# Self attention units with unscaled probabilities, and the experts' products spread over five places

## The chip, the cores and the metric

One Trainium2 chip. The program runs on 8 cores, each with its own queries; no core sends anything to another. The metric is the time of the slowest core on the device, in microseconds. Every row below is of core 3, the slowest core of the profiled execution.

## The reference

Six residual blocks follow one another on x (4 x 512 x 256): self attention with a capped linear bias, cross attention over a context of 1601 tokens with a mask, a low-rank mixture of 8 experts, a second self attention (over the batch axis, since the reference reads x as sequence first), a second cross attention (16 heads, no mask), and a mixture of 8 experts of which two are gated per token. What the change touches:

```python
x = x + _L0_attn_ref(_layernorm(x), ...)     # 16 heads of 16: the "units"
x = x + _L0_xattn_ref(_layernorm(x), ctx_768, mask_BxS2_bk0, ...)
x = x + _L0_ffn_ref(_layernorm(x), ...)
x = x + _L1_attn_ref(_layernorm(x), ...)     # the second self attention
x = x + _L1_xattn_ref(_layernorm(x), ctx_768, ...)
x = x + _L1_ffn_ref(_layernorm(x), ...)      # uses the experts
...
scores = einsum('bhqd,bhkd->bhqk', q, k) * D ** (-0.5) + bias
out = einsum('bhqk,bhkd->bhqd', softmax(scores), v)     # first self attention
...
for e in range(E):                                      # E = 8, hidden 1024
    h = xt @ w_in[e].T
    y = y + gates[:, e:e + 1] * (h @ w_out[e].T)
```

There is no function between the two matrices of an expert, so the kernel forms the 256 x 256 product of w_in and w_out of each expert once, early, and applies it to the tokens at the end.

## The kernel before, in words

The program is a row of stages, each closed by a barrier of all engines. Inside a stage every engine has its own queue in program order, and semaphores tie them: `wait_ge` holds the queue of that engine. Nothing is scheduled for the writer; the order of the work is that of the code. The core's 256 tokens (64 queries of 4 batches) are in X, in two tiles of 128 rows; the first self attention and the first cross attention also carry 4 summary tokens in a third tile.

Most products take operands in the type fp32r, split into a high part (a copy by ScalarE) and a low part (the rest, by VectorE or GpSimd), and add three products: high-high, low-high, high-low. A product with plain fp32 operands needs no split and is recorded as two passes.

**The unit stage** (`self_units`, before from 61.9 to 187.7 us) does the first self attention. A unit is 128 rows of probabilities: two heads of 64 queries against 512 keys. There are 32 units and unit 0, which holds the summary tokens. Slot s treats units 2s-1 and 2s; four units with the same batch and half of the channels make a group, 8 groups in all. In a slot TensorE's queue holds: `scores(s)`; value products of an earlier group (`values`, six products of 512 columns; in slots 2 and 3 `token_values`, 24 products of 256 columns each); then for each unit of the slot before `turn`, four transposes of its probabilities, and `expert`, twelve products. VectorE's `least` adds the bias and finds the maximum, ScalarE's `exponent` takes the exponential with its sum, VectorE's `weigh` multiplies by the inverse of the sum into PR, and after the transposes ScalarE's `lift` and VectorE's `lower` write the high and low parts PH and PL. Value products multiply a whole group's heads at once, so the wanted parts lie on a diagonal of the result; `mask` and `pick` on VectorE take them out. The experts' weights come in halves (`first`, `second`, double buffered, 1 MB a half); ScalarE raises them and GpSimd lowers them into FS and SS. A finished expert goes through `take_expert` and wep to the DRAM tensor `we`, from which the last stage reads it.

**The query stages** (`cross_queries`, three of them: 195 to 223, 506 to 532, 708 to 725) build the projected queries of a cross attention. 4 jobs "q" and 16 others (a, c) go round the 8 PSUM banks; ScalarE takes the high part of each result and VectorE the low part. In the first two, SP also brings the first context block in parts (`raw_in`), which ScalarE, VectorE and GpSimd split.

**The second self attention** (`attention1`, 468 to 501) is short: plain fp32 projections of four batches on TensorE, then a chain of small VectorE steps with one exponential of ScalarE for each of batches 1 to 3, one transpose of A for each batch, AT lifted by ScalarE, a projection, and X.

## Time and profile before

| | us |
|---|---|
| median of 3 runs | 929.13 |
| lowest and highest | 929.07, 945.21 |
| profiled execution, whole | 927.93 |
| span of its slowest core (core 3) | 926.2 |
| spans of the cores | 910.6 to 926.2 |
| TensorE busy, share of the span | 771.0, 83% |
| VectorE, ScalarE, GpSimd busy | 529.1, 475.6, 291.4 |

A busy time is a sum over stages with different limits, so it tells only which engine to look at first. In the timelines below a row stands for several instructions in a row of the same form: start, length of the whole row, engine, line, operation, output and inputs, how many, and in brackets how long the engine was idle ahead of it and what released it. A length of a product includes its passage through the array, so the time that one product costs is the distance between starts. In the windows "PEclk" is the granted clock of TensorE: 1.00 is 2.4 GHz and 0.50 is 1.2 GHz, the two levels; between them both occurred.

### The profile page before, as it was taken

To read this page: it belongs to the slowest core of one execution; us is meant where nothing else is said; L and a number is where in the kernel's file an instruction comes from. 1 tells how busy PE (TensorE), PEld (TensorE's weight loads), DVE (VectorE), ACT (ScalarE), POOL (GpSimd) and SP (SyncE) were. 2 spreads that over 40 slices of the span, in tenths; PEclk is the share of its full clock that TensorE was granted. 3 is DMA by queue.
4 is the path that set the end of the run, shared out by engine and by line. 5 is a ranking of instruction groups with operands and counts; after the bars stand their busy time and mean duration, and the time that the engine had idled before them with its cause. 6 is when DMAs were issued, how large, how long until landed. Compare 5 with 4: busy or idle time off the path is not lost. (4 is left out here: it accounts for less than half of the span.)

```text
span 926.2 us, 13942 instructions; the slowest of 8 cores (910.6 to 926.2 us)
## 1 busy us (share of the span) xinstructions
PE 771.0 (83%) x4910; PEld 704.5 (76%) x4910; DVE 529.1 (57%) x1298; ACT 475.6 (51%) x913; POOL 291.4 (31%) x173
## 2 busy tenths in 40 slices
PE   1699999835999999997462489999996699999957
PEld 1678888634989898985331489999986699999955
DVE  5637888745455556553554536565654456566544
ACT  3445777335747475451111655766653466565531
POOL 0765978234515151000301532433320143241000
PEclk9799999966999999997775679999997799999987
DMA  8015577153212110000402432213103131212030
GB/s 238 2 19 158 165 223 228 46 167 127 90 38 65 64 56 1 2 1 1 136 1 73 150 106 93 87 42 122 61 4 96 72 118 58 81 56 73 21 92 12
DMA packets 42958, 75.09 MB, mean 81 GB/s; under 512 B 3973, under 2 KB 32138, under 8 KB 42890
## 3 DMA queue, kind: packets, MB, share of 16 engines
q1 hardware_dynamic: 42890, 74.21, 25.8%
q8 instruction: 40, 0.66, 0.3%
q14 instruction: 28, 0.23, 0.1%
HBM read 69.74 MB, written 4.46 MB: 80 GB/s over the span
## 5 line engine op out<-in xcount | busy, mean ns | idle before, releaser
L1086 PE MATMUL banks<-NA,TH 128*128 128x384 f32 (+2 forms) x676 | 200.8, 364 | 0.0
L1087 PE MATMUL banks<-NA,TL 128*128 128x192 f32 (+2 forms) x676 | 170.4, 252 | 0.0
L1191 DVE TENSOR_TENSOR TL<-banks,TH 128x512 fp32r<-128x512 f32 (+1 forms) x208 | 115.0, 554 | 72.1 <-ACT TH L1131 71.7
L1131 ACT ACTIVATE TH<-banks 128x512 fp32r<-128x512 f32 (+1 forms) x208 | 101.0, 490 | 98.6 <-PE banks L1072 97.5
L1161 ACT ACTIVATE PR<-banks,mneg 128x804 f32<-128x804 f32 (+1 forms) x104 | 96.1, 929 | 90.0 <-DVE mneg L1228 90.0
L1086 PEld LDWEIGHTS banks<-NA,TH 128*128 128x128 f32 (+2 forms) x676 | 122.0, 180 | 6.5 <-issue 1.3
L1087 PEld LDWEIGHTS banks<-NA,TL 128*128 128x128 f32 (+2 forms) x676 | 124.1, 184 | 0.2
L1196 DVE TENSOR_REDUCE mx<-banks 128x2 f32<-128x804 f32 (+1 forms) x104 | 102.4, 985 | 25.0 <-PE banks L1057 24.9
L1057 PE MATMUL banks<-DM,QD 65*128 65x402 f32 (+1 forms) x208 | 92.2, 443 | 26.1 <-PEq L97 19.1
L1072 PE MATMUL banks<-ident,PR 128*128 128x128 f32 (+2 forms) x676 | 107.0, 271 | 4.5 <-DVE TL L1191 2.0
L1072 PEld LDWEIGHTS banks<-ident,PR 128*128 128x128 f32 (+2 forms) x676 | 83.7, 142 | 18.0 <-issue 9.6
L796 POOL TENSOR_TENSOR NA<-raw_in,NA 128x1344 fp32r<-128x1344 f32 (+1 forms) x20 | 57.9, 2893 | 104.4 <-ACT NA L775 104.4
L784 POOL TENSOR_TENSOR BL<-raw_in,A 128x1608 fp32r<-128x1608 f32 x10 | 36.5, 3650 | 168.6 <-ACT A L768 168.6
L1204 DVE COPY OT<-banks 64x64 f32<-64x64 f32 x48 | 10.4, 216 | 116.3 <-PE banks L1105 116.3
L1057 PE MATMUL banks<-A,QA 128*128 128x402 f32 (+1 forms) x208 | 75.2, 362 | 0.0
L1057 PE MATMUL banks<-A,QL 128*128 128x402 f32 (+1 forms) x208 | 74.7, 359 | 0.0
L1057 PE MATMUL banks<-CM,QC 128*128 128x402 f32 (+1 forms) x208 | 74.2, 357 | 0.0
L1057 PE MATMUL banks<-BL,QA 128*128 128x402 f32 (+1 forms) x208 | 74.1, 356 | 0.0
L1057 PEld LDWEIGHTS banks<-DM,QD 65*128 65x128 f32 (+1 forms) x208 | 39.9, 192 | 28.0 <-issue 19.7
L482 PE MATMUL banks<-SS,FS 128*128 128x256 f32 x384 | 54.9, 294 | 0.0
L482 PEld LDWEIGHTS banks<-SS,FS 128*128 128x128 f32 x384 | 49.3, 196 | 0.0
L392 POOL TENSOR_TENSOR FS<-first,FS 128x1024 fp32r<-128x1024 f32 x16 | 38.4, 2400 | 29.7 <-ACT FS L547 29.6
(254 smaller groups left out, 1558.6 us busy)
## 6 DMA issues: line engine op xcount, KB each, us to landing
raw_in<-in_ctxA SPq DMA_DIRECT2D x12, 804.0 KB, 4.5
raw_in<-in_ctxC SPq DMA_DIRECT2D x12, 804.0 KB, 4.3
first<-in_w_in SPq DMA_DIRECT2D x16, 512.0 KB, 5.9
second<-in_w_out1T SPq DMA_DIRECT2D x16, 512.0 KB, 7.1
raw_in<-in_ctxN SPq DMA_DIRECT2D x12, 672.0 KB, 4.0
raw_in<-in_ctxN SPq DMA_DIRECT2D x12, 576.0 KB, 3.8
we<-wep SPq DMA_DIRECT2D x16, 256.0 KB, 7.7
NA<-we SPq DMA_DIRECT2D x16, 256.0 KB, 4.3
```

The lines of the kernel that those rows point to most:

```text
L392: pool.tensor_tensor(FS[:, h % 2, 1, :, :], first[:, h % 2, :, :], raw(FS[:, h % 2, 0, :, :]), ALU.subtract).then_inc(e_low1, 1)
L482: last = pe.matmul(EB[:, m * C:(m + 1) * C], FS[:, h % 2, u, k, m * P:(m + 1) * P], SS[:, h % 2, v, k, :], start=(i == 0 and m == 0 and k ...
L784: ins = pool.tensor_tensor(g["BL"][:, s, :], x[:, 0, :], raw(g["A"][:, s, :]), ALU.subtract)
L796: ins = pool.tensor_tensor(low, src, raw(high), ALU.subtract)
L1057: last = pe.matmul(bank[c][0:r, 0:CH], x, k, start=(i == 0), stop=(i == len(parts) - 1))
L1072: last = pe.transpose(J[0:k, o:o + r], PR[0:r, n % 2, t * P:t * P + k], ident[0:r, 0:r])
L1086: pe.matmul(J[0:r, 0:2 * CC], TH[0:k, t * r:(t + 1) * r], NA[0:k, b % 2, t, :], start=(t == 0), stop=False)
L1087: last = pe.matmul(J[0:r, 0:CC], TL[0:k, t * r:(t + 1) * r], NA[0:k, b % 2, t, 0:CC], start=False, stop=(t == KT - 1))
L1131: act.activation(TH[0:k, t0 * r:t1 * r], TB[i % 2][0:k, 0:(t1 - t0) * r], ACT.Copy).then_inc(high, 1)
L1161: act.activation(PR[0:r, n % 2, 2 * hf * CH:2 * (hf + 1) * CH].rearrange("p (c k) -> p c k", c=2), SBK[0:r, 2 * hf:2 * hf + 2, 0:CH], ACT. ...
L1191: dve.tensor_tensor(TL[0:k, t0 * r:t1 * r], TB[i % 2][0:k, 0:(t1 - t0) * r], raw(TH[0:k, t0 * r:t1 * r]), ALU.subtract).then_inc(low, 1)
L1196: dve.tensor_reduce(mx[0:r, n % 2, 2 * hf:2 * hf + 2], SBK[0:r, 2 * hf:2 * hf + 2, 0:CH], AX.X, ALU.min).then_inc(mx_done, 1)
```

## The change

It does these things at once.

1. In the unit stage the probabilities go unscaled through transposes and value products. ScalarE writes the exponential straight into PR; `weigh` is gone. Value products are made per unit instead of per group: the unit's transposed probabilities are the weights, and the 32 value channels of its two heads the moving operand, high and low side by side (64 columns), then 32 columns for the low part of the probabilities. The sums of a group's four units are inverted in one step (`invert`), spread by GpSimd (`weights`), and multiplied into the group's result (`gather`); one product with a constant matrix (`fold_heads`) turns the result, and ScalarE's `pick` takes it out of a bank that held scores.
2. Expert products are plain fp32, straight from the loaded weights. No engine splits them.
3. Experts 0 to 2 stay in the unit stage (slots 3 to 8). Experts 3 to 5 go one to each query stage, half ahead of the jobs and half behind the four q jobs, with bank 7 taken for it, so that the jobs go round seven banks. Experts 6 and 7 go to the second self attention, loaded in the norm ahead of the first mixture.

The core of the diff:

```diff
 # self_units, TensorE
-                        pe.wait_ge(weighed, 1 if s == 2 else 2 * s - 3)
+                        pe.wait_ge(exped, 1 if s == 2 else 2 * s - 3)
+                    if s >= 6 and s % 2 == 0:
+                        pe.wait_ge(picked, (s - 4) // 2)
...
-                            last = pe.matmul(OB[:, :], (VH, VL)[u][:, b * NT + t, m * P:(m + 1) * P], (PH, PL)[v][:, n % 2, t, :],
-                                             start=(t == 0 and i == 0), stop=(t == NT - 1 and i == 2))
+                    for t in range(NT):
+                        pe.matmul(sums_of_units[:, i, :, :], PH[:, k % 4, t, :], V[:, :, b * NT + t, heads], start=(t == 0), stop=False)
+                        last = pe.matmul(sums_of_units[:, i, 0, :], PL[:, k % 4, t, :], V[:, 0, b * NT + t, heads], start=False, stop=(t == NT - 1))
+                    last.then_inc(used, 1)
+
+                def fold_heads(n):
+                    pe.wait_ge(z_ready, n + 1)
+                    pe.matmul(folded(n), Z[:, :, :].rearrange("p u c -> p (u c)"), fold[:, :], start=True, stop=True).then_inc(fold_ready, 1)
...
+                    if w == 0:
+                        pe.wait_ge(masked, 2)
...
-                        for n, (u, v) in enumerate(PRODUCTS):
-                            last = pe.matmul(EB[:, m * C:(m + 1) * C], FS[:, h % 2, u, k, m * P:(m + 1) * P], SS[:, h % 2, v, k, :],
+                        last = pe.matmul(EB[:, m * C:(m + 1) * C], first[:, h % 2, k, m * P:(m + 1) * P], second[:, h % 2, k, :],
...
                     for i in range(2):
+                        if i < len(units(s - 2)) and s >= 3:
+                            values(units(s - 2)[i])
                         if i < len(units(s - 1)):
                             turn(units(s - 1)[i])
-                        if s < SLOTS:
-                            expert(2 * (s - 1) + i)
+                        if i == 1 and s >= 5 and s % 2 == 1:
+                            fold_heads((s - 5) // 2)
+                        if s >= 3 and quarters < 2 * HALVES:
+                            expert(quarters)
+                            quarters += 1
 # self_units, ScalarE
-                    act.activation(J[:, :], J[:, :], ACT.Exp, bias=mneg[:, j:j + 1], scale=-1.0, accum_out=sums[:, j:j + 1]).then_inc(exped, 1)
+                    act.activation(PR[:, k % 4, :], J[:, :], ACT.Exp, bias=mneg[:, j:j + 1], scale=-1.0, accum_out=sum_of(k)).then_inc(exped, 1)
...
+                        if i < len(units(s - 1)):
+                            lift(units(s - 1)[i])
+                        if i == 1 and s >= 5 and s % 2 == 1:
+                            pick((s - 5) // 2)
+                        if i < len(units(s)):
+                            exponent(units(s)[i])
 # cross_queries: SP, TensorE, ScalarE
+                sp.wait_ge(x_ready, 1)
+                self.load_next(sp)
+                for v, done in enumerate((x_high, x_low)):
+                    sp.wait_ge(done, 1)
+                    sp.dma_start(self.we[hosted, v], raw(wep[:, v, :]).rearrange("p (k n) -> p k n", k=CK)).then_inc(we_out, 16)
+                sp.wait_ge(we_out, 32)
...
+                pe.wait_ge(self.xb_in, 32 * turns)
+                expert(0, KP2)
                 for i, (kind, p, h) in enumerate(jobs):
-                    J = bank[i % 8][:, 0:tok]
+                    J = bank[i % 7][:, 0:tok]
...
+                    if i == PAIRS:
+                        expert(KP2, KF).then_inc(x_ready, 1)
...
+                    if i == PAIRS + 4:
+                        act.wait_ge(x_ready, 1)
+                        act.activation(wep[:, 0, :], bank[7][:, :], ACT.Copy).then_inc(x_high, 1)
 # attention1, TensorE (behind the projections, ahead of the transposes of A)
+                for i in range(ME):
+                    pe.wait_ge(self.mid_in[i], 32)
+                    if i >= 1:
+                        pe.wait_ge(e_out, i)
+                    for k in range(KF):
+                        for m in range(CK):
+                            last = pe.matmul(bank[5][:, m * C:(m + 1) * C], self.ef[:, i, k, m * P:(m + 1) * P], self.es[:, i, k, :],
+                                             start=(k == 0 and m == 0), stop=(k == KF - 1), skip_group_check=True)
+                    last.then_inc(e_done, 1)
```

How the instructions stand on the engines, at two places. The first is TensorE's queue in a late slot of the unit stage. KH, KL are the split keys, QZ the queries, PR the probabilities, PH and PL their transposed parts, VH, VL (now V) the values, SS and FS the split expert weights. Before:

```order
L429 MATMUL banks<-KH,QZ 128x512 x4
L429 MATMUL banks<-KL,QZ 128x512 x2
L455 MATMUL banks<-PH,VH 128x512
L455 MATMUL banks<-PH,VL 128x512
L455 MATMUL banks<-PL,VH 128x512
...
L439 MATMUL banks<-ident,PR 128x128 x4
L482 MATMUL banks<-SS,FS 128x256 x12
```

Now, the end of one slot and the start of the next, where no expert is left:

```order
L469 MATMUL banks<-V,PL 128x32
L454 MATMUL banks<-ident,PR 128x128 x4
L475 MATMUL banks<-fold,Z 128x64
L444 MATMUL banks<-KH,QZ 128x512 x4
L444 MATMUL banks<-KL,QZ 128x512 x2
L468 MATMUL banks<-V,PH 128x64
```

Six wide value products in a slot have become sixteen of 64 and 32 columns, the expert rows between the transposes are gone here, and every second slot ends in the fold, with the next scores behind it.

The second place is ScalarE's queue in the second self attention. sc holds the scores, ex and wep the finished expert, AT the turned result. Before:

```order
L1474 ACT_TABLE_LOAD
L1474 ACTIVATE sc<-sc 128x16
L1474 ACTIVATE sc<-sc 128x24
L1474 ACTIVATE sc<-sc 128x32
L1477 ACTIVATE AT<-banks 128x256 x2
```

Now:

```order
L1557 ACTIVATE sc<-sc 128x32
L1562 ACTIVATE ex<-banks 128x512
L1566 ACTIVATE wep<-ex 128x512
L1562 ACTIVATE ex<-banks 128x512
L1566 ACTIVATE wep<-ex 128x512
L1569 ACTIVATE AT<-banks 128x256 x2
```

Both experts' copies stand between the last exponential and the lift of AT.

## Rows read from the trace of the kernel before

**Rows 1.** Windows by stage: busy of PE, PEld, DVE, ACT, POOL; clock, DMA, GB/s.
```profile
72.00:174.00 102.00, 101.39 (x728) 88.96 (x727) 84.55 (x185) 71.36 (x133) 73.37 (x44) 0.98 0.56 173
...
195.00:223.00 28.00, 11.57 (x72) 10.80 (x72) 16.69 (x42) 16.72 (x46) 18.18 (x13) 0.62 0.50 150
...
468.00:501.00 33.00, 19.00 (x44) 10.59 (x44) 18.52 (x50) 2.62 (x6) 1.45 (x2) 0.66 0.00 1
506.00:532.00 26.00, 10.90 (x72) 10.28 (x73) 12.87 (x26) 15.85 (x31) 16.06 (x11) 0.63 0.55 174
708.00:725.00 17.00, 9.45 (x72) 8.94 (x72) 11.40 (x25) 9.58 (x25) 1.83 (x2) 0.78 0.24 70
```

**Rows 2.** Timeline of TensorE, one slot of the unit stage.
```profile
142.37 0.74 PE L429 MATMUL banks<-KH,QZ 32*128 32x512 f32 x4
...
143.27 0.50 PE L455 MATMUL banks<-PH,VH 128*128 128x512 f32 x1
...
144.77 0.60 PE L439 MATMUL banks<-ident,PR 128*128 128x128 f32 x4
145.12 1.67 PE L482 MATMUL banks<-SS,FS 128*128 128x256 f32 x12
...
148.60 0.51 PE L429 MATMUL banks<-KH,QZ 32*128 32x512 f32 x2
```

**Rows 3.** Timeline of TensorE, narrow products and plain fp32 products.
```profile
425.39 2.69 PE L1105 MATMUL banks<-UT,WV 128*128 128x32 f32 x20 [0.54 <-DVE UT L1243]
...
455.74 3.72 PE L1388 MATMUL banks<-wb,mid 128*128 128x256 f32 x16 [1.92 <-DVE mid L1417]
```

**Rows 4.** Windows around changes of the granted clock.
```profile
72.40:75.80 3.40, 3.40 (x18) 3.40 (x18) 3.33 (x10) 1.94 (x5) 0.00 (x0) 0.50 0.69 181
423.90:427.40 3.50, 2.96 (x25) 2.80 (x25) 0.62 (x3) 0.18 (x1) 0.00 (x0) 0.99 0.00 0
427.40:429.50 2.10, 0.69 (x4) 0.58 (x3) 1.27 (x8) 0.00 (x0) 0.00 (x0) 0.50 0.00 0
475.10:482.80 7.70, 7.68 (x24) 4.18 (x22) 4.00 (x12) 0.00 (x0) 0.00 (x0) 1.00 0.01 2
707.30:710.70 3.40, 0.34 (x2) 0.34 (x3) 1.62 (x2) 2.00 (x2) 1.86 (x2) 0.99 0.48 121
905.60:909.10 3.50, 3.45 (x17) 3.45 (x17) 0.00 (x0) 1.09 (x1) 0.00 (x0) 0.50 0.00 0
```

**Rows 5.** Timeline, lift on ScalarE and lower on VectorE.
```profile
73.84 0.60 ACT L534 ACTIVATE PH<-banks 128x512 fp32r<-128x512 f32 x1
...
75.29 0.68 DVE L607 TENSOR_TENSOR PL<-banks,PH 128x512 fp32r<-128x512 f32 x1
```

**Rows 6.** Timeline, slot 3 and the end of the unit stage.
```profile
84.46 0.73 PE L429 MATMUL banks<-KH,QZ 32*128 32x512 f32 x4
...
183.30 0.69 DVE L614 TENSOR_TENSOR small<-banks,own 128x512 f32<-128x512 f32 x1 [2.75 <-PE banks L455]
...
187.27 0.42 DVE L675 TENSOR_TENSOR X<-banks,X 128x256 f32<-128x256 f32 x1 [0.47 <-PE banks L496]
```

**Rows 7.** Timeline of ScalarE and VectorE, second self attention.
```profile
492.41 0.23 ACT L1474 ACTIVATE sc<-sc 128x32 f32<-128x32 f32 x1 [3.83 <-DVE sc L1515]
...
500.23 0.42 DVE L1527 TENSOR_TENSOR X<-banks,X 128x256 f32<-128x256 f32 x1 [1.18 <-PE banks L1467]
```

**Rows 8.** Timeline of the query stages, and DMA windows 450 to 452.
```profile
222.60 0.47 DVE L949 TENSOR_TENSOR QD<-banks,QC 64x256 fp32r<-64x256 f32 x2
...
517.37 3.83 SPq L840 DMA_DIRECT2D raw_in<-in_ctxN  x2
...
525.03 6.12 POOL L868 TENSOR_TENSOR NA<-raw_in,NA 128x1344 fp32r<-128x1344 f32 x2 [2.71 <-ACT NA L930]
...
714.92 3.27 PE L889 MATMUL banks<-qT,WK 64*128 64x256 f32 x36
...
450.00:452.00 2.00, 2.00 (x7) 1.65 (x7) 1.53 (x7) 0.23 (x1) 0.00 (x0) 0.69 0.92 281
```

More of the change, by code:

```diff
@@ L34 @@
 KP2 = KF // 2
-NW0 = 8
+NW0 = 10
+UE = 3
+ME = 2
+IN_UNITS, IN_QUERIES, IN_MIDDLE = range(UE), range(UE, E1 - ME), range(E1 - ME, E1)
 EPS = 1e-5
@@ L406, in _ @@
                             pool.tensor_tensor(X[:, t, :], X[:, t, :], bo[:, :], ALU.add).then_inc(x_based, 1)
-                for h in range(2 * GROUPS - 2, HALVES):
-                    lower(h)
+                    weights(n - 2)
+                weights(GROUPS - 2)
+                weights(GROUPS - 1)
             @block.tensor
@@ L576, in _ @@
                         act.activation(WO[:, 0, :, :], wout[:, :, :], ACT.Copy).then_inc(wo_high, 1)
-                    for k in units(s):
-                        exponent(k)
-                    for k in units(s - 1):
-                        lift(k)
-                    if s == 14:
+                    if s >= 5 and s % 2 == 1:
+                        lift_sums((s - 5) // 2)
+                    if s >= 5 and s % 2 == 1 and (s - 5) // 2 < UE:
+                        take_expert((s - 5) // 2)
+                    for i in range(2):
+                        if i < len(units(s - 1)):
[4 more added lines that the diff above has]
+                            exponent(units(s)[i])
+                    if s == 12:
                         raise_out(0)
+                lift_sums(GROUPS - 1)
                 raise_out(2)
+                pick(GROUPS - 1)
                 raise_out(1)
@@ L617, in pick, with lower @@
-                def pick(n):
-                    b, m = divmod(n, CK)
-                    dve.wait_ge(masked, out_turn[n] + 1)
-                    dve.tensor_reduce(AT[:, m, b * QN:(b + 1) * QN], diag[:, :, :].rearrange("p h q -> p q h"), AX.X, ALU.add).then_inc(picked, 1)
+                def lower(k):
+                    dve.wait_ge(high, k + 1)
+                    if k >= 4:
+                        dve.wait_ge(used, 2 if k == 4 else k - 2)
+                    dve.tensor_tensor(PL[:, k % 4, :, :], TB[k % 2][:, :].rearrange("p (t q) -> p t q", t=NT), raw(PH[:, k % 4, :, :]), ALU.subtract).then_inc(low, 1)
```

316 lines of the change are left out of this document (178 added, 138 removed).

## Prediction

> Letters for the parts of a slot: S the scores of its two units, V value products, T the transposes of one unit, E expert products. All times are of core 3's profiled execution.
>
> **What bounds the kernel now.** First the table by stage [rows 1]: in the unit stage TensorE is busy 101.4 of 102 us at a granted clock of 0.98, so this stage is TensorE's. The three query stages (195 to 223, 506 to 532, 708 to 725) and the second self attention (468 to 501) have TensorE busy 11.6 of 28, 10.9 of 26, 9.5 of 17 and 19.0 of 33 us: mostly something else ends them. The profile's chain of waits follows only the last stage, so each stage is read by itself. Next one slot of the unit stage on TensorE [rows 2]: S takes 0.90 us, V 1.50 (six products of 512 columns), then T and E twice over 3.83 (T 0.35, so E 3.1 of it), together 6.23. The sixteen slots are alike but for the token products in slots 2 and 3. ScalarE and VectorE work 71 and 85 of the 102 us and end nothing. Then the rows that price narrow products and plain fp32 products [rows 3], and the stretches that show when the clock is at 2.4 GHz and when at 1.2 [rows 4].
>
> **The unit stage, step by step.** Removed: five of eight experts, and in the three that stay the split into high and low parts (ScalarE's, GpSimd's), the scaling of the probabilities on VectorE, the mask and pick of a group. On TensorE all of the old E goes, 16 x 3.1 = 50 us.
>
> Added on TensorE. An expert product is now plain fp32, recorded as two passes; sixteen passes of 256 columns take 3.72 us [rows 3], 0.22 each. A quarter is eight passes, 1.76 us, and slots 3 to 8 have two: 3.5 us a slot, 21 in all. The value products are now 16 a slot with 64 or 32 moving columns, each with new 128-column weights. The nearest row is the product with 32 columns and new weights: 20 in 2.69 us at the full clock [rows 3], at most 0.13 each; at the low clock 17 narrow ones fill 3.45 us [rows 4], 0.21 each, of which half is 0.107. I take 0.112, so V is 1.8 us a slot where it was 1.5. Fewer columns buy nothing, since weights are the price.
>
> Head. The first T no longer waits for VectorE's scaling. But slots 1 and 2 have no E to fill with, and the 48 token products wait for transpose, lift (0.60) and lower (0.68) [rows 5]; they then take 5.6 us at the full clock, and part of this place was at the low clock already (72.4 to 75.8, [rows 4]), +2.3. Slot 3, before at 84.46 [rows 6], starts at 82.5.
>
> Slots 3 to 8. S 1.0, V 1.8, T 0.9, E 3.5, changes of kind and the fold 0.2: 7.4. Six are 44.4, and 1.3 once for the token masks ahead of the first expert: 128.2. The loads of the halves (1 MB in a slot) have 7.4 us where they had 6.2, so I cost them at nothing.
>
> Slots 9 to 16, without an expert. At the full clock S 1.0, V 1.8, T 0.9, changes 0.2: 3.9. In odd slots the fold comes last, and the next S waits for ScalarE's pick behind the lift (0.60): 1.05 more. A pair is 8.85 where it was 12.5.
>
> **The clock in these slots.** The stretch 423.9 to 427.4 is the nearest thing to them: TensorE busy 2.96 of 3.5 us with 32-column products and tiny transposes, at 0.99, and the next one, from 427.4, is at 0.50. From 905.6 to 909.1 it is busy throughout with products whose weights are the price, and the clock stays at 0.50; the wide fp32 products of 475.1 to 482.8 run at 1.00 [rows 4]. So busy time alone did not hold or raise the clock. The new slots lie between: transposes, which stream as much as they load, beside narrow V and an S that uses 32 rows. A pair has 1 us idle as well. I take it that the clock falls to 1.2 GHz about one slot after the last expert and stays there, because at 1.2 GHz V is an even larger share (3.4 of 6.9).
>
> The Trainium skill ("TensorE: Matmul & The Clock Gate", Part 1: The HAM clock gate) says that the clock is gated to half when the engine has been idle and passed in full when it has been busy. By that rule the slots, busy nine tenths, stay at 2.4 GHz and the sum ends in the first rival below; the row that ends at 427.4 speaks against it.
>
> At 1.2 GHz: S 1.7, V 16 x 0.213 = 3.4, T 1.7, changes 0.1, together 6.9; an odd slot 8.05 with fold and the rest of the wait. Four pairs 59.8, less 3.1 for the first slot at the full clock: 56.7, and slot 16 ends at 184.9. Behind it the summary product (0.8), V, T and fold of the last units (5.6), V of the very last two (3.4): 194.7. Then lift, add, multiply, fold, pick, bias, lower, project, add: 7.5 at this clock (before, the same place took 4.4, from 183.3 to 187.7, with mask and pick). End 202.2 against 187.7 [rows 6]: **+14.5**. At the full clock the same steps give 128.2 + 35.4 + 5.9 + 5.6 = 175.1: -12.6.
>
> **The second self attention: +7.5.** The first expert follows the projections at 482.8, 32 passes x 0.22 = 7.0, and sits under VectorE's chain. The second must wait until ScalarE empties the bank, and ScalarE has that copy behind its last exponential at 492.41 [rows 7]: start 493.3. TensorE idles 3.5 us ahead of it, so some of it is at 1.2 GHz: 7.0 to 12, I take 9.7, end 503. The transposes of A stand behind it; then ScalarE's two copies (0.6 each), AT 0.7, the projection 1.9 (warmer than before), X 0.6: 508.0 against 500.65. The write of the low part ends at about 508.3. Bounds +4.5 to +11.
>
> **The query stages.** The first half of a hosted expert runs while TensorE would wait for weights, and warms it: nothing. The second half, 16 passes, 3.5 us, stands between q and the other jobs.
> First stage: ScalarE is late anyway because of the context load, so 0.7 of it shows, then 0.6 and 0.7 for the two copies, and the DMA: the next expert (2.1 MB) queues behind the context parts, and both writes of the finished one behind that. At the 280 GB/s of a full queue [rows 8] this ends at 224.5 against 223.1. I take +3, with 1.3 to 6 for the rate and VectorE's longer queue.
> Second stage: the context parts are issued from 517.37 to 521.2, GpSimd ended the stage at 531.15 [rows 8]. Now 0.6 + 2.1 + 0.5 MB from 521.2 at 280 GB/s is 11.4, with 2 to start and land 535: +3.8, bounds +2 to +7.
> Third stage: no load, but nothing to hide behind. The other jobs started at 714.92 [rows 8]; now both halves and q from 708 are 3.5 + 2.9 + 3.5 = 9.9 at the full clock, which this core had from 707.3 to 710.7 [rows 4], so 717.9 to 720. With the copies +4.2, bounds +3 to +6.
> The four loads added in the norm ahead of the first mixture take 2 us of SP, which delay VectorE there, but GpSimd, waiting for weights already queued, ends that stage: nothing, at most +1. Together the hosts cost 7.5 + 3 + 3.8 + 4.2 = **+18.5** (12 to 28).
>
> **Sum.** 14.5 + 18.5 = +33.0 on the profiled execution's 927.9 (span 926.2 and 1.7 around it), or 962.1 from the median of 929.1, which lies 1.2 above it. Own range of this case 950 to 974: the clock may come back for a slot or fall two slots later (3 us a slot), and the hosts' bounds.
>
> **Rivals.**
> 1. The clock holds in slots 9 to 16. For it: busy nine tenths, no long idle. Against: the stretch that ended at 427.4. Then -12.6 + 18.5 = +5.9: **935** (928 to 945), not slower by what can be told. It decides at the granted clock after about 134 us: 2.4 GHz there, and the stage is under 115 us.
> 2. The hosts are nearly hidden and the clock holds: the second expert of the attention starts earlier than I work out, the transfers land sooner. -12.6 + 6 : **922**. Against: ScalarE's order puts the copy behind the third exponential whatever TensorE does.
> 3. The clock also drops in the slots with experts or in the head, and the expert passes double for part of them: 3.5 us a slot for three slots: **975** (970 to 985). Against: fp32 passes of 256 columns held the full clock in the stretch from 475.1.
> 4. The change doesn't shorten V's chain but lengthens another: ScalarE or VectorE ends the bare slots. They have 2.9 and 3.0 us of work in 3.9; against, and at 1.2 GHz it would not be seen.
>
> **How the numbers follow.** Forecast case 0.68, rival 1 0.20, rival 2 0.04, rival 3 0.08, rival 4 inside the first two. The predicted time is the forecast case's, 962. What a measurement of this kernel can tell from no change is 2%, 18.6 us: 910.5 and 947.7. Faster needs rival 2 with more than it has: 0.03. Same: rivals 1 and 2, and a tail of the forecast case: 0.27. Slower: 0.70. The range 932 to 974 leaves out part of rivals 1 to 3.
>
> **What would show it.** In the new profile: TensorE's granted clock at 0.5 in the last third of the unit stage, slots of 7 to 8 us there (3.9 to 5 if I am wrong), 7.4 us in slots 3 to 8; narrow V products 0.11 us apart at the full clock and 0.21 at the low; unit stage 140 us against 126; in the attention the second expert from about 25 us after the stage's start and the stage at 40 us; query stages 31, 28 and 21 us. The forecast is wrong first of all if the clock holds, or if the weights of the narrow products load under other work.

## The result and the profile after

The changed kernel takes 983.3 us (median of 5 runs, 978.4 to 1006.3) where the kernel before takes 929.1: the ratio is 1.058, 95% interval 1.055 to 1.061. The direction was forecast; the 962 was 21 us short, and 983.3 lies outside the range. The profiled execution took 980.2 us, its slowest core, 0, has a span of 978.4. In some executions of either kernel one half of the chip shows a lower granted clock and the time is some per cent longer (1006.3 and 945.2 are such), and the ratios compare the others.

First the table by stage of the changed kernel, core 0, columns as in [rows 1]: the unit stage, the first query stage, the norm ahead of the first mixture, that mixture, the second self attention, the second and the third query stage.

```profile
62.70:209.50 146.80, 133.82 (x690) 115.28 (x690) 57.63 (x142) 49.96 (x126) 9.85 (x23) 0.71 0.19 57
216.90:244.90 28.00, 18.82 (x104) 16.10 (x104) 17.29 (x43) 17.32 (x47) 18.71 (x13) 0.74 0.76 237
...
461.70:488.40 26.70, 1.54 (x6) 1.15 (x6) 3.35 (x12) 1.98 (x3) 0.00 (x0) 0.52 0.80 183
488.40:505.00 16.60, 12.21 (x50) 9.37 (x50) 11.28 (x24) 1.51 (x2) 7.49 (x8) 0.75 0.47 150
510.40:551.00 40.60, 32.86 (x108) 23.44 (x108) 18.56 (x50) 4.84 (x10) 4.06 (x4) 0.83 0.07 26
556.50:584.90 28.40, 19.22 (x104) 16.35 (x104) 16.27 (x27) 16.58 (x31) 16.31 (x10) 0.74 0.72 228
...
757.40:779.70 22.30, 16.47 (x105) 14.38 (x105) 12.01 (x26) 10.42 (x26) 1.80 (x1) 0.86 0.26 78
```

Two rows stand out. In the unit stage the mean clock is 0.71 where [rows 1] have 0.98. And in the norm ahead of the mixture, 26.7 us long, no engine works for more than 3.4 us. Since cores differ, these are the medians over all eight cores of each profiled execution, from the start of a stage to the start of the next one:

| stage | before | after | change | forecast |
|---|---|---|---|---|
| units (first to last instruction) | 125.9 | 144.2 (135.9 to 146.7) | +18.3 | +14.5 |
| norm ahead of the mixture | 6.1 | 22.0 (16.6 to 26.7) | +15.9 | 0 |
| first mixture | 16.2 | 17.2 | +1.0 | 0 |
| second self attention | 32.8 | 40.4 | +7.6 | +7.5 |
| query stages 1, 2, 3 | 25.8, 23.6, 17.4 | 28.7, 28.5, 22.1 | +2.9, +4.9, +4.7 | +3, +3.8, +4.2 |
| sum | | | +55.3 | +33 |

The two times differ by 54.2. The table comes to 1.1 more, since stages that it leaves out became shorter (the cross stages behind the second and the third query stage by 2.0 and 1.7 us by the median). Of the miss of 21 us, 16 is one stage that I had costed at nothing, and 4 is in the units.

**Where the norm's time went.** The timeline of SP's queue in this stage, start, duration of the issue, and what it copies:

```profile
468.00 0.74 SPq L1390 DMA_DIRECT2D bo<-in_b_out  x1
468.78 0.71 SPq L1393 DMA_DIRECT2D ef<-in_w_in  x1
469.53 4.44 SPq L1393 DMA_DIRECT2D es<-in_w_out1T  x1
474.01 10.65 SPq L1393 DMA_DIRECT2D ef<-in_w_in  x1
484.70 2.86 SPq L1393 DMA_DIRECT2D es<-in_w_out1T  x1
...
488.46 0.55 PE L1436 MATMUL banks<-wr,HT 128*1 128x8 f32 x16 [21.93 <-PEq L101]
```

The four 1 MB loads that the change adds are not issued in 2 us but hold SP for 18.7 us. The first took 0.71 us to issue, the others 2.86 to 10.65 while the DMA engines were 80% busy in this stage; I read this as loads that wait in the issue for those ahead of them, which no run shows by itself. The stage closes with a barrier of all engines (L101), SP comes to it last, and TensorE's first product of the mixture has waited 21.93 us.

**Where the units' time went.** Windows of core 0: three in slot 3, then slots 4 to 8, slot 9, slot 10, and the rest:

```profile
83.70:87.00 3.30, 1.04 (x9) 0.55 (x7) 2.91 (x7) 2.25 (x6) 0.00 (x0) 1.00 0.00 0
87.00:90.00 3.00, 3.00 (x14) 2.91 (x15) 1.60 (x4) 0.43 (x1) 0.00 (x0) 0.54 0.00 0
90.00:93.00 3.00, 3.00 (x9) 2.37 (x9) 1.35 (x3) 0.84 (x3) 0.00 (x0) 0.50 0.03 5
...
98.20:136.00 37.80, 36.28 (x235) 30.69 (x234) 16.42 (x39) 14.60 (x37) 3.08 (x8) 1.00 0.45 139
136.00:141.00 5.00, 4.28 (x35) 3.62 (x36) 3.65 (x9) 2.92 (x7) 0.00 (x0) 1.00 0.28 107
141.00:145.00 4.00, 4.00 (x23) 3.62 (x21) 1.11 (x4) 0.96 (x4) 1.16 (x3) 0.60 0.01 4
145.00:203.00 58.00, 53.22 (x240) 47.17 (x239) 23.25 (x57) 20.11 (x54) 2.37 (x6) 0.50 0.00 1
```

A "bare" slot is one without an expert. On core 0 the clock falls at the start of slot 10, the second bare one, and stays at 1.2 GHz, as forecast; by core slot 10 takes 4.4 to 6.8 us; slots 11 to 15 take 8.2, 6.8, 8.9, 6.8, 8.2 us on every core, where 8.05 and 6.9 were forecast in turn. What was not forecast stands in the first three rows: at the head of slot 3 TensorE waits, and then runs at 1.2 GHz beside experts. A window of core 4 at the same place, then the timeline of TensorE of core 0 there, and in two bare slots:

```profile
86.00:90.00 4.00, 4.00 (x28) 3.10 (x27) 1.11 (x5) 1.26 (x3) 0.40 (x1) 1.00 0.02 4
```

```profile
84.30 0.40 PE L444 MATMUL banks<-KL,QZ 32*128 32x512 f32 x2
86.96 0.27 PE L468 MATMUL banks<-V,PH 128*128 128x64 f32 x1 [2.25 <-DVE Z L648]
...
155.03 1.22 PE L444 MATMUL banks<-KH,QZ 32*128 32x512 f32 x4 [0.57 <-ACT AT L565]
...
157.06 0.40 PE L468 MATMUL banks<-V,PH 128*128 128x64 f32 x1
157.27 0.37 PE L469 MATMUL banks<-V,PL 128*128 128x32 f32 x1
157.48 0.40 PE L468 MATMUL banks<-V,PH 128*128 128x64 f32 x1
...
164.54 0.39 PE L468 MATMUL banks<-V,PH 128*128 128x64 f32 x1 [1.04 <-DVE Z L637]
```

VectorE's token masks (L648) stand behind both lowers, and hold TensorE for 2.25 us on all eight cores. On six of them the clock then falls and slot 3 takes 11.1 to 14.4 us; on cores 4 and 7 it stays at 2.4 GHz after the same wait, and the slot takes 9.4. Forecast was 8.7 with the wait. Slot 7 takes 7.7 to 13.5 us, forecast 7.4: seven cores wait 0.4 to 1.5 us for an expert's low part there, and on three of these (1, 5, 6) the clock falls as well. Slots 4 to 6 and 8 take 7.1 to 7.4 us on all cores. The value products stand 0.21 us apart at the low clock, as forecast. The extra time of an odd bare slot was forecast as one wait of 1.05 us for ScalarE's pick; the rows show 0.57 for the pick and, ahead of the value products, 1.04 for VectorE's `gather` (Z), which the forecast did not have.

### The profile page after: what moved, and what is told of

It reads as the page before. It is cut to its first block and busy times, and to the rows that moved or that the text cites. A ratio compares the mean times of both kernels' runs of the same rounds, so it can differ in the third digit from the quotient of the medians.

```text
span 978.4 us, 13952 instructions; the slowest of 8 cores (956.4 to 978.4 us)
## 1 busy us (share of the span) xinstructions
PE 819.7 (84%) x4958; PEld 743.2 (76%) x4958; DVE 498.5 (51%) x1239; ACT 448.2 (46%) x899; POOL 221.2 (23%) x149
## 5 line engine op out<-in xcount | busy, mean ns | idle before, releaser
L550 ACT ACTIVATE PH<-banks 128x512 fp32r<-128x512 f32 x33 | 19.7, 597 | 77.0 <-PE banks L454 77.0
L624 DVE TENSOR_TENSOR PL<-banks,PH 128x512 fp32r<-128x512 f32 x33 | 22.8, 691 | 61.2 <-ACT PH L550 61.2
L468 PE MATMUL banks<-V,PH 128*128 128x64 f32 x128 | 44.0, 359 | 5.3 <-DVE Z L637 3.1
```

The costliest lines, as they stand in the source:

```text
L468: pe.matmul(sums_of_units[:, i, :, :], PH[:, k % 4, t, :], V[:, :, b * NT + t, heads], start=(t == 0), stop=False)
L624: dve.tensor_tensor(PL[:, k % 4, :, :], TB[k % 2][:, :].rearrange("p (t q) -> p t q", t=NT), raw(PH[:, k % 4, :, :]), ALU.subtract).then_i ...
```

## The experiments

Medians are device times in us; ratios are against the kernel before, which ran beside each group. The changed kernel has 1.058. In the diffs UE is the number of experts in the unit stage and ME of those in the second self attention; lines are cut where "..." stands. "Unit stage" is the median over the cores of the profiled execution, with the extremes.

**1. The loads moved out of the norm** (late_loads).

```diff
 def load_middle(self, sp):
-        for i, e in enumerate(IN_MIDDLE):
-            for dst, src in ((self.ef, "w_in1"), (self.es, "w_out1T")):
-                sp.dma_start(dst[:, i, :, :], ...)
+def load_mid(self, sp, i):          # the same two loads, of expert i
 def mixture0, sync block:
+    self.load_mid(sp, 0)
 def attention1, sync block:
+    self.load_mid(sp, 1)
```

> The changed kernel, but the four 1 MB loads of the second self attention's experts are taken out of the norm ahead of the first mixture: two are issued by SP in the first mixture, two at the start of the second self attention. Theory 1 (SP cannot issue them while the DMA queue is full, so SP reaches the norm stage's closing barrier 19 us late and every engine waits): the norm stage goes back from 26.7 to about 7.6 us, the mixture stays at 16 us or grows by 1 to 3 (its SP now issues 2 MB), the attention is unchanged, and the kernel is 15 to 19 us shorter than the changed one, near 962. Theory 2 (the norm and mixture wait for the bytes of the mixture's weights, which share the queue): the wait moves into the mixture, which grows by 10 us or more, and the kernel gains under 5 us.

Ratio 1.045 (1.038 to 1.051), median 971.9: about 12 us less than the changed kernel, where 15 to 19 were expected. (By the median over the cores of the profiled executions it is 15.7; the slowest core gained less.) The norm stage goes to 6.1 to 8.2 us on all cores. SP's issues of this kernel, core 4, the second load still held for 3.5 us but in a stage that goes on working:

```profile
473.11 0.38 SPq L1394 DMA_DIRECT2D ef<-in_w_in  x1
473.54 3.54 SPq L1394 DMA_DIRECT2D es<-in_w_out1T  x1
```

Theory 1 holds for the norm: SP's issues held the stage open. The mixture takes 14.0 to 20.8 us by core, where it had 17.0 to 18.2.

**2. What holds the clock: extra products in the bare slots** (fill_wide, fill_narrow, fill_more). Nothing reads their results.

```diff
+def fill():
+    pe.wait_ge(p_low, UE)
+    for x in range(2):     # fill_narrow: range(5), fill_more: range(4)
+        pe.matmul(EB[:, :], VH[:, x % (B * NT), 0:P], KH[:, x % CK, x % B, :], start=True, stop=True)
+        # fill_narrow: EB[:, 0:2 * D] and KH[:, x % CK, x % B, 0:2 * D], which are 32 columns
 if s >= 3 and quarters < 2 * HALVES:
     ...
+elif s >= 3:
+    fill()                 # twice in a slot
```

> The changed kernel with four extra products of 512 columns in each slot of the unit stage that has no expert (slots 9 to 16 and the tail behind them), into the bank that the experts have left; nothing reads them. Theory A (the clock falls in these slots because what TensorE does there is bounded by loading weights, with few columns moved): the extra columns keep it at 2.4 GHz, and slots 9 to 16 take 3.9 + 1.0 = about 5 us instead of 7.5, so the unit stage is 15 to 22 us shorter although it does more. Theory B (the clock falls because of the idle of about 1 us in each odd slot): the filler covers part of that idle too, so the clock may hold here as well; the run with narrow fillers tells the two apart. If neither holds, the clock stays at 1.2 GHz and the slots are 2 us longer, the kernel 16 us slower.

> As the run with wide fillers, but the filler of a slot is ten products of 32 columns, each with new 128-column weights: about the same TensorE time at the full clock (10 x 0.11 = 1.1 us), few columns. Theory A (columns moved): the clock still falls about one slot after the last expert, slots 9 to 16 take 7.5 + 10 x 0.21 = 9.6 us, the kernel is about 15 us slower than the changed one. Theory B (idle): the clock holds as with the wide fillers, and the slots take about 5 us, the kernel 15 to 20 us faster.

> The changed kernel with eight extra products of 512 columns in each slot without an expert (twice the earlier wide filler, which held the clock for only two to three slots more). Theory A (columns moved hold the clock): now it holds in all of slots 9 to 16, each of 3.9 + 2.0 = about 6 us, and the last slots and the tail too, so the unit stage is about 15 us shorter than the changed kernel's on the same core in spite of the extra 16 us of products. Theory B (idle or waits alone let it fall): it falls again after two or three slots and a slot is then 7.5 + 4 = 11 us, the kernel some 30 us slower than the changed one.

| kernel | ratio | unit stage | slots 9 to 15, typical core |
|---|---|---|---|
| changed | 1.058 | 144.2 | 4.7 5.8 8.2 6.8 8.9 6.8 8.2 |
| fill_narrow (10 of 32 columns a slot) | 1.075 (1.071 to 1.080) | 157.8 | 5.2 8.8 9.2 8.8 9.4 8.8 9.2 |
| fill_wide (4 of 512) | 1.061 (1.058 to 1.064) | 146.8 | 5.1 4.6 6.6 8.5 9.2 8.5 9.0 |
| fill_more (8 of 512) | 1.041 (1.036 to 1.047) | 131.2 (126.4 to 142.3) | 5.8 5.6 5.9 5.6 6.6 5.6 5.9 |

Windows of fill_narrow (core 0, from slot 9) and then of fill_more (core 0, slots 8 to the tail):

```profile
128.00:132.00 4.00, 4.00 (x30) 3.94 (x29) 2.13 (x5) 2.65 (x7) 0.24 (x1) 0.75 0.22 83
132.00:136.00 4.00, 4.00 (x21) 3.27 (x17) 0.76 (x2) 0.07 (x1) 0.92 (x3) 0.50 0.00 0
136.00:215.00 79.00, 76.33 (x353) 70.57 (x353) 26.01 (x66) 22.13 (x60) 2.37 (x6) 0.52 0.00 1
```

```profile
124.00:186.00 62.00, 60.34 (x415) 50.68 (x414) 31.00 (x77) 27.20 (x72) 3.52 (x9) 1.00 0.03 10
```

Both kernels have TensorE busy 97% of these windows; with narrow products the clock is at 1.2 GHz, with wide ones at 2.4. Doing more work made the kernel faster: eight useless wide products a slot took 13 us off the unit stage. They did not hold the clock without exception: on core 1 it fell in slots 13 and 14 (9.3 and 10.2 us). Half as many held the clock for one to three slots longer only, and the gain went into their own time: fill_wide missed its 15 to 22 us. In fill_narrow the clock fell within 128 to 132 us, a window without idle. So busy time alone does not hold the clock, and theory B (idle alone) fails on fill_narrow.

The Trainium skill ("TensorE: Matmul & The Clock Gate", Part 1: The HAM clock gate) has the clock follow how busy the engine is. By that the narrow filler, at 97% busy, would have held it; the window at 0.52 disagrees.

**3. Twice the columns for the same weights** (double_columns).

```diff
-sums_of_units = OB[:, 0:2 * C // 2]...
+sums_of_units = OB[:, :]...[:, :, :, 0:2 * D]
 ...
-heads = slice(m * P + i * 2 * D, m * P + (i + 1) * 2 * D)
+heads = slice(m * P + i // 2 * 4 * D, m * P + (i // 2 + 1) * 4 * D)
+o = i * 8 * D - i % 2 * 2 * D
-pe.matmul(sums_of_units[:, i, :, :], PH..., V[:, :, b * NT + t, heads], ...)
+pe.matmul(OB[:, o:o + 8 * D]..., PH..., V[:, :, b * NT + t, heads], ...)
 ... # and OB[:, o:o + 4 * D] for PL
```

> The changed kernel, with each value product of the unit stage over 128 or 64 columns instead of 64 or 32 (the two neighbouring head pairs at once, of which one is used), the same number of products and of weights. Weights are the price of these products by my reading, so at an equal clock a product should cost the same 0.11 us at 2.4 GHz and 0.21 at 1.2. Theory A (columns moved): the clock holds longer or for the whole of slots 9 to 16, slots of about 4 to 4.4 us, and the kernel is up to 25 us faster; or, if twice the columns are still too few, the clock falls as before and the kernel takes the same time. Theory B (idle alone): nothing changes, 978 to 983 again. If columns are the price of these products after all, V takes twice as long and the kernel is 15 us or more slower.

Ratio 1.056 (1.052 to 1.059), the changed kernel's. Slots 4, 5 and 6 take 7.1 to 7.4 us, and slots 12 to 15 take 6.8, 8.9, 6.8, 8.2 as before. Groups of this kernel's value products at the low clock, core 0: line, operation, count, busy time in us and mean ns of one:

```profile
L469 PE MATMUL banks<-V,PH 128*128 128x128 f32 x44 | 19.1, 454 | 2.7 <-DVE Z L640 2.7
L471 PE MATMUL banks<-V,PL 128*128 128x64 f32 x44 | 15.9, 362 | 0.0
```

They fill 35.0 us for 88 products, 0.40 each; the changed kernel's, at half the columns, 42.3 us for 109, 0.39 each (records overlap, so the sum is above the spacing):

```profile
L468 PE MATMUL banks<-V,PH 128*128 128x64 f32 x55 | 22.1, 402 | 2.7 <-DVE Z L637 2.7
L469 PE MATMUL banks<-V,PL 128*128 128x32 f32 x54 | 20.2, 374 | 0.0
```

That shows the step on which V was costed: between 32 and 128 columns the price does not change, so it is that of the weights. The clock fell all the same.

**4. The same experts, spread** (one_quarter, five_in_units, five_spread).

```diff
 # one_quarter: one quarter a slot, slots 3 to 14
-if s >= 3 and quarters < 2 * HALVES:
+if s >= 3 and i == 1 and quarters < 2 * HALVES:
-if s >= 5 and s % 2 == 1 and (s - 5) // 2 < UE: take_expert((s - 5) // 2)
+if s >= 7 and s % 4 == 3 and (s - 7) // 4 < UE: take_expert((s - 7) // 4)
 # five_in_units: UE = 3 -> 5, ME = 2 -> 0
 # five_spread: both, quarters one, one, two over slots 3 to 17
```

> The changed kernel with its twelve expert quarters of the unit stage put one into each of slots 3 to 14 instead of two into each of slots 3 to 8; nothing else moves but the takes of the finished experts. If a quarter in a slot (1.8 us of fp32 products of 256 columns) is enough to hold the clock, slots 3 to 14 take 3.9 + 1.8 = 5.7 us, and only slots 15 and 16 may fall: the unit stage is 13 to 18 us shorter than the changed kernel's, the kernel about 965. If the clock falls all the same once a slot is half narrow products, slots 3 to 14 take 6.9 + 3.5 = 10.4 to 11.5 us each and the stage is 30 us longer or more. A fall somewhere between gives no change.

> The changed kernel with the two experts of the second self attention put into the unit stage instead (five there, two quarters in each of slots 3 to 12; three in the query stages as before). At the low clock a slot without an expert takes 7.5 us on average, at the full clock a slot with two quarters 7.3: so two more experts cost the unit stage nothing (-3 to +3 us), and the attention gives back 7.9 us and the norm stage its 14 to 19 us of SP's blocked issues. The kernel is 20 to 27 us shorter than the changed one, 952 to 962. The rival, that TensorE's time adds up whatever the clock does, has 4 x 3.5 = 14 us more in the unit stage and a gain of 8 to 13 us only.

> As the kernel with five experts in the unit stage, but their twenty quarters lie in slots 3 to 17 in the pattern one, one, two, so that no slot is without one. If one quarter a slot holds the clock, the sum is fifteen slots of 3.9 us and twenty quarters of 1.76, 94 us from the start of slot 3 at 82.5, and a tail of about 10: the unit stage ends near 187 to 195, and with the query stages' +8 the kernel takes 935 to 943, 35 to 45 us less than the changed one. If one quarter does not hold it, the slots with one take 10.4 us, the stage ends after 215 and the kernel is at 965 or more.

one_quarter: ratio 1.031 (1.026 to 1.035), unit stage 121.4 (118.1 to 123.1), 23 us less than the changed kernel for the very same work. Its window, core 2, slots 4 to 14, and two of core 4 in slot 7:

```profile
90.00:150.00 60.00, 59.78 (x423) 50.44 (x422) 35.21 (x85) 32.01 (x79) 5.78 (x15) 1.00 0.29 88
```

```profile
108.00:110.00 2.00, 2.00 (x13) 1.99 (x13) 1.36 (x3) 1.65 (x5) 0.00 (x0) 0.67 1.08 374
110.00:112.00 2.00, 2.00 (x6) 1.56 (x5) 0.78 (x2) 0.85 (x4) 0.40 (x1) 0.50 0.08 24
```

Slots take 5.4 to 5.9 us. Only slots 7 and 11 take 7.3, on the seven cores other than core 2: TensorE does not wait there, but the clock is at 1.2 GHz for about 3 us. So a quarter a slot held the clock nearly, not fully, throughout, and why it fell in these two slots is open. The prediction's slot at the full clock, 3.9 us, and one quarter, 1.76, make 5.7: the first rival's price of a slot was sound, only its condition, the full clock, was not met in bare slots. five_in_units: 1.028 (1.023 to 1.032), unit stage 140.4 with two more experts than the changed kernel, that is at no cost, since they fill slots that run at the low clock otherwise. Its rival, times that add up, had +14. five_spread: 1.009 (1.006 to 1.012), median 936.4, unit stage 123.1; 935 to 943 was expected.

**5. The token masks ahead of the lowers** (early_masks).

```diff
+if s == 2:
+    least(3)
+    least(4)
+    token_mask(0)
+    token_mask(1)
 for i in range(2):
-    if i < len(units(s)):
+    if i < len(units(s)) and s != 2:
         least(units(s)[i])
     ...                    # lower, as before
-if s == 2:
-    token_mask(0)
-    token_mask(1)
```

> The changed kernel with one change of order on VectorE in slot 2 of the unit stage: minimum of both score banks, then the two token masks, then the two lowers (before: minimum, lower, minimum, lower, masks last). Theory: TensorE's wait of 2.25 us for the masks at the head of slot 3 lets the clock fall for the next 4 to 10 us, which is why slot 3 took 9.4 to 14.4 us by core. With the masks under the token products the wait is under 0.5 us, slot 3 takes 7.2 to 7.5 us on all cores, the unit stage is 2 to 7 us shorter and the kernel near 975. Rival: the clock in slot 3 falls because of the narrow products there, whatever the wait; then slot 3 loses only the 2 us of wait and still varies by core.

Ratio 1.053 (1.050 to 1.055), median 974.6. Slot 3 takes 7.3 us on all eight cores, at the full clock (window of core 4, slot 3):

```profile
79.00:86.50 7.50, 7.42 (x51) 6.27 (x49) 4.78 (x11) 4.95 (x12) 0.00 (x0) 1.00 0.01 2
```

So a wait of 2.25 us cost 2.1 us where the clock held, and up to 7.1 where it fell. The Trainium skill ("TensorE: Matmul & The Clock Gate", A second HAM failure mode: psum-queue depth-cycling) tells of frequent short idles between groups of products that make the clock go down and up again; in slot 3 it was one idle of 2.25 us, and on six cores of eight. Slot 7 still takes 7.9 to 14.7 us.

**6. All of it together, and the query stages** (four_spread, four_late_next, four_warm, four_att_loads, four_early_wv, four_all, four_all_again). four_spread has UE = 4 and ME = 1, two quarters in slot 3 and one in each of slots 4 to 17, the early masks, and the attention's loads in the mixture.

```diff
 # four_late_next, query stage:  - self.load_next(sp)     cross stage: + self.load_next(sp)
 # four_warm, slot 1:            + warm(4)  ...turn(0)...  + warm(3)   (512 columns each)
 # four_att_loads: load_mid(sp, 0) at the start of attention1, not in mixture0
 # four_early_wv (on four_att_loads), VectorE in the query stage:
-    if p == 1: dve.wait_ge(w_high, 4); WV low parts
+    if p == 0: dve.wait_ge(w_high, 4); WV low parts
 # four_all, four_all_again: four_early_wv + late_next + warm
```

> What the runs so far point to, together: four experts in the unit stage, their sixteen quarters in slots 3 to 17 (two in slot 3, then one in each), three in the query stages, one in the second self attention with its loads issued in the first mixture, and the token masks ahead of the lowers. Unit stage 118 to 122 us (five_spread had 121 to 128 with four quarters more and late masks), norm back to 7.6, the attention's one expert under VectorE's chain for at most 1.5 us, query stages 0, +3 and +4: about 927.9 - 6 + 8 = 930, 925 to 935. If the one expert in the attention is as dear as the second (7 us), 936.

> As the kernel with four experts spread, but a query stage no longer issues the loads of the next hosted expert; the cross stage behind it does, after its context loads. If the second query stage is 3 us longer because of what its DMA queue carries (2.1 MB of weights ahead of the writes of the finished expert), it goes back to 24.5 to 26 us and the kernel is 2 to 3 us shorter; the third query stage, which loads nothing, stays at 21. If it is longer because of TensorE's extra products or the copies, nothing changes.

> As the kernel with four experts spread, with seven products of 512 columns that nothing reads in slot 1 of the unit stage, where TensorE waits for the first exponentials: four before the first transposes, three behind them. If idle time there is what drops the clock at 71 us (0.5 until 75), the token products run at 2.4 GHz and slot 3 starts 1 to 3 us earlier on the cores where it started at 20 to 21 us after the stage's start; if the fillers lie on the path instead, slot 3 starts up to 1.6 us later.

> The kernel with four experts spread, with the two 1 MB loads of the attention's expert issued at the start of the second self attention instead of in the first mixture. If SP's blocked issues hold the mixture stage open (18 to 22 us by core where the kernel before has 13 to 17), the mixture goes back to 13 to 17 us; the expert's products start about 14 us into the attention, by which time 2 MB have landed, so the attention stays at 32 to 34 us, and the kernel is 4 to 5 us shorter, near 925. If the mixture waits for the bytes of its own weights, it stays at 18 to 22.

> As four_att_loads, and in each query stage VectorE makes the low parts of the value weights (128x512 and 64x512, both operands in SBUF) four jobs earlier, ahead of the hosted expert's low part and of GpSimd's subtractions on the context. In the traces the second of these takes 3.40 us in the first two query stages, where GpSimd works on its first context part, and 0.69 in the third, where it does not; in the kernel before it took 3.5 in the first and 0.69 in the second. Theory: this operation waits for GpSimd's, and the four last jobs behind it end the stage; moved, it takes 0.69 or lies where nothing waits, and the first two query stages take 25 to 27 us instead of 28.5 to 29, the kernel 4 to 6 us less, near 920. Rival: GpSimd's or the copies' chain ends the stage, then both stay at 28.5.

> As four_early_wv, with the next expert's loads issued in the cross stage and the seven filler products in slot 1 of the unit stage. Taken alone each of the two moved the kernel by 1 us or less. With the query stages bounded by the context's arrival instead, the loads may matter now: 917 to 921, or the same as four_early_wv within 1 us if not.

> The kernel four_all once more, on a chip with undisturbed runs. From its undisturbed cores (911 to 921 us) I expect a median of 918 to 922 against 927 to 929 of the kernel before: 0.6 to 1.1% faster. If the cores' spans do not add up to that, because the stages wait for the slowest transfer on each core, 925 to 928 and no difference.

| kernel | ratio | unit stage | query stages 1, 2, 3 (medians) | mixture |
|---|---|---|---|---|
| four_spread | 1.003 (1.001 to 1.005) | 114.7 | 29.1, 28.6, 22.1 | 21.4 |
| four_late_next | 1.004 (1.001 to 1.007) | 111.8 | 29.1, 28.5, 22.1 | 18.9 |
| four_warm | 1.001 (0.999 to 1.004) | 113.0 | 29.2, 28.8, 22.1 | 20.9 |
| four_att_loads | 1.000 (0.994 to 1.006) | 113.1 | 29.1, 28.7, 22.1 | 18.4 |
| four_all_again | 0.994 (0.992 to 0.996) | 113.4 | 26.8, 27.0, 20.9 | 18.8 |

four_spread came out as expected, 929.4 us, with its one expert in the attention at no cost (32.4 us). four_late_next leaves the second query stage where it was: the next expert's load in the queue, by which I had costed that stage, is not what ends it in this kernel. four_att_loads was to gain 4 to 5 us and gained nothing that the runs can tell. In four_warm slot 3 starts 16.7 to 18.3 us after the stage's start where four_spread has 18.1 to 20.9; the gain is within what the runs can tell. four_early_wv and four_all have no ratio, since too few of their executions can be compared; four_all ran again as four_all_again, for which 918 to 922 us was expected.

Timeline of the changed kernel, core 0, second query stage, first GpSimd and then VectorE:

```profile
576.82 6.46 POOL L906 TENSOR_TENSOR NA<-raw_in,NA 128x1344 fp32r<-128x1344 f32 x2 [6.92 <-ACT NA L982]
...
576.69 0.67 DVE L1009 TENSOR_TENSOR WV<-OT,WV 128x512 fp32r<-128x512 f32 x1
577.39 3.40 DVE L1010 TENSOR_TENSOR WV<-OT,WV 64x512 fp32r<-64x512 f32 x1
```

The same operation in the kernel before, second query stage of core 4, where GpSimd began 0.03 us later than it and not 0.57 earlier; and moved, in four_all_again, core 0:

```profile
515.43 0.69 DVE L955 TENSOR_TENSOR WV<-OT,WV 64x512 fp32r<-64x512 f32 x1
...
515.46 6.13 POOL L868 TENSOR_TENSOR NA<-raw_in,NA 128x1344 fp32r<-128x1344 f32 x2 [2.70 <-ACT NA L930]
```

```profile
514.74 0.69 DVE L1019 TENSOR_TENSOR WV<-OT,WV 64x512 fp32r<-64x512 f32 x1
```

An operation of 0.69 us takes 3.40 when it starts after GpSimd's subtraction has begun. On every core it ends 0.55 us after the first of GpSimd's two operations, so it waited for that one. The hosted expert had pushed it there in the second stage; in the first it stood there already (3.5 and 3.4 us in the two kernels). Moved ahead, it takes 0.69 to 1.11 us. Against four_att_loads the stages of four_all_again are 2.4, 1.7 and 1.2 us shorter; the third, where the operation took 0.69 already, shows that the order as such brings a part.

Two things limit this gain. First, the loads. In four_early_wv, with the next expert's loads still in the queue, the second query stage takes 28.4 us as in four_att_loads (28.7), although its engines end 1.6 us earlier; in four_all and four_all_again, without them, it takes 27.1 and 27.0. (The first and the third stage of four_early_wv take 27.0 and 20.9.) Two windows of four_early_wv, core 4, ahead of the next stage (524.4): no engine works, while the DMA engines are first busy and then done.

```profile
520.00:522.00 2.00, 0.00 (x0) 0.00 (x0) 0.00 (x0) 0.00 (x0) 0.12 (x1) 0.50 1.07 383
522.00:524.00 2.00, 0.00 (x0) 0.00 (x0) 0.00 (x0) 0.00 (x0) 0.00 (x0) 0.50 0.15 55
```

SP waits there for the finished expert's writes, which landed 7.5 and 10.5 us after their issue, behind 2 MB of loads. So the queue that I had costed is a second limit, hidden while VectorE's order is the first. This rests on one profiled execution.

Second, the cross stages behind give the gain back. The one behind the third query stage takes 165.9 us in four_all_again where it took 164.5, the one behind the second 167.3 where it took 164.7 (four_late_next). The same four microseconds of the former, 8 us after its start, core 1 of four_late_next and then of four_all_again:

```profile
722.60:726.60 4.00, 3.98 (x26) 3.84 (x27) 1.49 (x4) 3.76 (x6) 1.60 (x1) 1.00 0.01 4
```

```profile
717.90:721.90 4.00, 3.47 (x12) 3.34 (x13) 0.33 (x2) 3.36 (x6) 1.10 (x1) 0.57 0.00 0
```

The clock falls there once more, on all eight cores of four_all_again and on one of four_late_next. A query stage that is shorter did not by itself make the kernel shorter.

All repairs together make a kernel that beats both: 923.7 us against 928.8, 0.6% faster than before (0.4 to 0.8% by the interval, and less than the 2% that the prediction took as the least change that can be told) and 6% faster than the changed one. Which of the last repairs brought it is not separated.

## Why the prediction was wrong, step by step

- **Direction and main mechanism: right.** Slower, because the bare slots are bounded by narrow products' weights and run at 1.2 GHz. Slot by slot the numbers hold: 7.1 to 7.4 us beside experts in slots 4 to 6 and 8 (forecast 7.4), 8.2 and 6.8 bare (8.05 and 6.9), one slot at the full clock after the last expert. Experiments 2, 3 and 4 show each half: weights are the price (the same slots with twice the columns), and with wide products in the slots the clock stays at 2.4 GHz, with few exceptions. Rivals 1 and 2 needed the full clock in bare slots, and it was at 0.50.
- **The failed step: "The four loads added in the norm ahead of the first mixture take 2 us of SP ... nothing, at most +1."** They hold SP for 18.7 us and cost 15.9 by the median, 19.1 on the slowest core. I took an issue for the 0.5 us that it has on an empty queue, although [rows 8] show two issues of 0.6 to 0.7 MB each taking 3.83 us together, and I never asked who waits for SP: the stage's barrier. Experiment 1 shows it: without the loads the stage takes 6.1 to 8.2 us.
- **Slot 3 and slot 7 were sized too small**: the step "1.3 once for the token masks" and 7.4 a slot. Measured by the median +18.3 against +14.5. The third rival (the clock drops in slots with experts) was true of slot 3 on six cores and of slot 7 on three; I had given it 0.08 as a case of its own and not as part of the forecast. (Its own sum, 962.1 and 3 x 3.5, is 972.6 and not 975.) Experiment 5 shows the cause in slot 3; for slot 7 only the wait of up to 1.5 us and the clock behind it were read, no run took that wait away by itself. In one_quarter the clock fell in slot 7 without any wait, so a wait is not the only thing that lets it fall.
- **The attention: right**, +7.6 against +7.5; with one expert (experiment 6) it costs nothing, so all of it is the second's, as costed.
- **The query stages: size nearly right, one cause wrong, so in part luck.** +12.5 against +11.0 in all. The second stage's step was the DMA queue; four_late_next took that load out and nothing moved, since VectorE's order of work ended the stage first. Both changed together bring 1.5 us of the second stage's 4.9 (28.5 to 27.0), the order alone nothing in four_early_wv; the rest, TensorE's products and the copies, is not separated.
- **Left open:** the first mixture is 18 to 21 us by the median in the kernels with the attention's loads moved (before 16.2). That SP's issues in it are the cause is not shown: without them it is 18.4 (four_att_loads), with them 21.4 (four_spread), but also 18.9 (four_late_next).
- **The range** was built from cases of the clock and the hosts' bounds; nothing in it priced a stage that the change touches only with a few loads.

## What to carry to other kernels

Price a DMA issue by the issues of the same size behind a filled queue, and ask which barrier its engine reaches next: big loads belong into a stage whose issuing engine has nothing to end. When work is taken off a bound TensorE, leave a share of wide products in every stretch rather than all of it in one: with the same twelve quarters the unit stage took 23 us less spread than bunched. Before a VectorE operation with both operands in SBUF is moved by a few microseconds, look at what GpSimd does where it lands. And when a stage has become shorter, look at the clock of the next one before the gain is counted.

## What the runs showed of the hardware

- TensorE at 97% busy ran at 1.2 GHz with 10 narrow filler products a slot (mean clock 0.52 over 79 us), and at 2.4 GHz with 8 of 512 columns (1.00 over 62 us, core 0). With a quarter of an expert a slot it was 1.00 over 60 us on core 2; the other seven cores had two falls of about 3 us in that time, with TensorE busy throughout.
- Value products with 64 and 32 moving columns and with 128 and 64 take the same time (slots of 6.8 and 8.2 us in both).
- An idle of 2.25 us on TensorE was followed by a stretch at 1.2 GHz in the middle of wide products on six cores, and by none on two; with the idle gone slot 3 was 2.1 to 7.1 us shorter.
- SP's issues of 1 MB loads took 0.4 to 0.7 us where little stood ahead of them in the queue, and 2.9 to 10.7 us behind others of the same size in the norm stage.
- A VectorE subtraction with both operands in SBUF (0.69 us) took 3.40 us when it began during a GpSimd subtraction, ending 0.55 us after it, while those with one operand in PSUM kept their 0.41 us beside the same operation.
